# One perceiver layer: the high and low parts of the first context scores waited for apart, and the last context block's values in three column parts

**Profile.** The page is one execution under the profiler, slowest core; times in us unless marked ns, Lnnn a source line. Parts: engine busy times, 40 slices in busy tenths (PEclk is TensorE's granted clock), DMA queues, the critical chain, the costliest instruction groups (busy, mean ns, idle before and its releaser), DMA issues.

```text
span 162.1 us, 2351 instructions
## 1 busy us (share of the span) xinstructions
PE 156.6 (97%) x794; PEld 107.9 (67%) x794; DVE 100.7 (62%) x196; ACT 84.2 (52%) x202; POOL 54.3 (33%) x54
## 2 busy tenths in 40 slices
PE   7999999999899999999999999999999988999993
PEld 2868887446456768766686776668576765445992
DVE  0486869985587595688787869777743316213332
ACT  3165558733125584683927658293757100898320
POOL 5100000669206442383573808357262301000000
PEclk9999999999999999999999999999999999999999
DMA  5999999999999999999999999999999930000001
GB/s 160 375 382 305 219 223 222 227 222 225 222 225 224 228 218 221 226 221 223 223 227 222 225 227 236 230 179 290 204 254 202 290 89 0 0 0 4 0 0 65
DMA packets 66443, 31.34 MB, mean 193 GB/s; under 512 B 23040, under 2 KB 64256, under 8 KB 66432
## 3 DMA queue, kind: packets, MB, share of 16 engines
q1 hardware_dynamic: 66288, 30.94, 95.2%
q10 hardware_dynamic: 144, 0.26, 0.7%
HBM read 25.43 MB, written 0.26 MB: 159 GB/s over the span
## 4 chain that ended last, share of the span: by engine, by line
PE 86%; issue 7%; DVE 2%; POOL 2%; ACT 1%; POOLq 0%; ACTq 0%
PE bank L450 18%; PE bank L606 8%; PE bank L402 7%; PE bank L497 6%; PE bank L466 6%; PE bank L468 6%; PE bank L467 6%; PE bank L548 4%; PE bank L565 3%; PE bank L382 3%; PE bank L390 3%; PE bank L506 2%; PE bank L629 2%; PE bank L627 2%; PE bank L396 2%
## 5 line engine op out<-in xcount | busy, mean ns | idle before, releaser
L357 POOL TENSOR_TENSOR wt_lo<-turned_split,wt_hi 128x512 fp32r<-128x512 f32 x40 | 50.4, 1280 | 67.0 <-ACT wt_hi L660 66.9
L660 ACT ACTIVATE wt_hi<-turned_split 128x512 fp32r<-128x512 f32 x40 | 24.7, 631 | 0.7 <-DVE turned_split L790 0.7
L790 DVE STREAM_TRANSPOSE turned_whole<-raw 128x512 f32<-128x512 f32 x34 | 22.5, 681 | 1.9 <-PE bank L450 1.8
L450 PE MATMUL bank<-turned_whole,xT_full 128*128 128x512 f32 x48 | 23.0, 594 | 0.1
L790 DVE STREAM_TRANSPOSE turned_split<-raw 128x512 f32<-128x512 f32 x34 | 22.5, 682 | 0.0
L731 ACT ACTIVATE p_sb<-bank,s_negmax 128x128 f32<-128x128 f32 x32 | 11.3, 366 | 19.6 <-DVE s_negmax L887 19.6
L466 PE MATMUL bank<-wt_hi,xT_hi 128*128 128x512 f32 x34 | 15.7, 462 | 0.0
L450 PE MATMUL bank<-turned_whole,aT_full 128*128 128x512 f32 x28 | 14.1, 592 | 0.0
L468 PE MATMUL bank<-wt_hi,xT_lo 128*128 128x512 f32 x34 | 13.4, 394 | 0.0
L467 PE MATMUL bank<-wt_lo,xT_hi 128*128 128x512 f32 x34 | 13.3, 392 | 0.0
L797 DVE TENSOR_TENSOR wt_lo<-bank,wt_hi 128x512 fp32r<-128x512 f32 x16 | 10.6, 686 | 4.4 <-ACT wt_hi L652 4.4
(11 more groups left out here) (126 smaller groups left out, 289.7 us busy)
## 6 DMA issues: line engine op xcount, KB each, us to landing
raw<-in_L_attn_w_qkv SPq DMA_DIRECT2D x36, 256.0 KB, 6.8
raw<-in_L_attn_w_dense SPq DMA_DIRECT2D x32, 256.0 KB, 6.2
raw<-in_ctx SPq DMA_DIRECT2D x3, 1024.0 KB, 9.5
ffn_wt<-in_L_attn_w_qkv SPq DMA_DIRECT2D x12, 256.0 KB, 7.0
raw<-in_ctx SPq DMA_DIRECT2D x4, 256.0 KB, 3.9
x_sb<-in_x ACTq DMA_DIRECT2D x1, 256.0 KB, 3.7
out<-raw SPq DMA_DIRECT2D x2, 128.0 KB, 1.8
ffn_wt<-in_L_ffn_W_gate SPq DMA_TRANSPOSE x1, 12.2
```

Of the source, the lines that this page charges most:

```text
L357: nc.gpsimd.tensor_tensor(wt_lo[:, n_split[u] % WT_SLOTS, :], turned(u), wt_hi[:, n_split[u] % WT_SLOTS, :].bitcast(F32), ALU.subtract).th ...
L450: nc.tensor.matmul(dst[:], full, turned(u), start=first, stop=False).then_inc(unit_used, 1)
L660: nc.scalar.activation(wt_hi[:, n_split[u] % WT_SLOTS, :], turned(u), ACT.Copy).then_inc(turned_hi_ready, 1)
L790: nc.vector.transpose(turned(u).rearrange("p (j b) -> p j b", b=32), part).then_inc(unit_turned, 1)
```

**Starting point.**

| what | before |
|---|---|
| median of 3 runs | 164.19 us (163.93 to 164.35) |
| the profiled execution's own time | 164.1 us |
| its span | 162.1 us |
| TensorE (PE) busy | 156.6 us, 97% |
| VectorE (DVE) busy | 100.7 us, 62% |
| ScalarE (ACT) busy | 84.2 us, 52% |
| GpSimd (POOL) busy | 54.3 us, 33% |
| chain that ended last, by engine | PE 86%, issue 7%, DVE 2%, POOL 2%, ACT 1% |

**Reference program.**

```python
x = x + _L0_xattn_ref(_layernorm(x), ctx_4096)      # x 1x128x512, ctx 1x2048x512
x = x + _L0_attn_ref(_layernorm(x), w_qkv, w_dense)  # w_qkv 6144x512, w_dense 512x4096
x = x + _L0_ffn_ref(_layernorm(x), W_gate, W_up, W_down)   # 1792 wide, silu(gate) * up

def _L0_xattn_ref(query, key):
    a = jnp.einsum('bqd,bkd->bqk', query, key)
    e = jax.nn.softmax(a, axis=-1)
    return jnp.einsum('bqk,bkd->bqd', e, key)
```

**Patch.** Three things are changed. In the first context block the product of high halves waits for the high half of its unit alone, and the wait for the low half stands ahead of the second product; the warm matmuls ahead of it are three instead of six. The values of the last context block come in parts of 256, 128 and 128 columns, each in a bank of its own, where before they came in two parts of 256. VectorE adds and takes statistics by these parts, with four sets of statistics of 128 columns instead of two of 256. As bank 5 now holds the third part, the first half of the second norm's transposes goes to bank 1.

```diff
-WARM_UP, WARM_FIRST, WARM_NORM, WARM_LAST = 7, 6, 6, 9
+WARM_UP, WARM_FIRST, WARM_NORM, WARM_LAST = 7, 3, 6, 9
...
+        x1_stats = sb("x1_stats", [P, 4, 6])
...
-        x_early, x_late = bank[7], bank[3:5]
-        norm_bank = [[bank[7], bank[6]], [bank[5], bank[6]], [bank[5], bank[6]]]
+        x_early, x_late = bank[7], bank[3:6]
+        norm_bank = [[bank[7], bank[6]], [bank[1], bank[6]], [bank[5], bank[6]]]
+        LATE_PARTS = [slice(0, D // 2), slice(D // 2, 3 * D // 4), slice(3 * D // 4, D)]
...
-                wait_unit_ready(pe, u)
+                if b != 0:
+                    wait_unit_ready(pe, u)
...
+                    if b == 0:
+                        pe.wait_ge(hi_ready, u + 1)
                     nc.tensor.matmul(dst[:], hi, w_hi, start=first, stop=False)
+                    if b == 0:
+                        pe.wait_ge(lo_ready, u + 1)
                     nc.tensor.matmul(dst[:], hi, w_lo, start=False, stop=False)
...
             def late_values(b):
                 pe.wait_ge(x_pT_copied, b + 1)
-                for n in range(2):
-                    s = slice(n * D // 2, (n + 1) * D // 2)
+                for n, s in enumerate(LATE_PARTS):
                     for t in range(TB):
                         mm = nc.tensor.matmul(x_late[n][:, s], xpT_sb[:, b, t * P:(t + 1) * P], raw[:, b, t, s],
                                               start=(t == 0), stop=(t == TB - 1))
...
-            for n in range(2):
-                s = slice(n * D // 2, (n + 1) * D // 2)
+            for n, s in enumerate(LATE_PARTS):
                 dve.wait_ge(x_pv_done, NCTX + n)
                 link(nc.vector.scalar_tensor_tensor(out=x1_sb[:, s], in0=x_late[n][:, s], scalar=x_scale[:, 1:2],
                                                     in1=x1_sb[:, s], op0=ALU.mult, op1=ALU.add))
-                half_stats(1, n, x1_sb)
+                for k in ((0, 1), (2,), (3,))[n]:
+                    nc.vector.bn_stats(x1_stats[:, k, :], x1_sb[:, k * D // 4:(k + 1) * D // 4]).then_inc(dve_done, 1)
+                    chain[0] += 1
             dve.wait_ge(dve_done, chain[0])
-            link(nc.vector.bn_aggr(mv[:, 1, :], stats[:, 1, :, :]))
+            link(nc.vector.bn_aggr(mv[:, 1, :], x1_stats[:]))
```

More of the change, by code:

```diff
@@ L305, in _ @@
                 if old is not None and old < NCTX:
-                    sp.wait_ge(x_pv_done, old + 1 if old < NCTX - 1 else NCTX + 1)
+                    sp.wait_ge(x_pv_done, old + 1 if old < NCTX - 1 else NCTX - 1 + len(LATE_PARTS))
                 elif old is not None:
@@ L319, in _ @@
                     sp.dma_start(part, quadrant_src(kind, i, q)).then_inc(raw_landed[slot], 16)
-            sp.wait_ge(x_pv_done, NCTX + 1)
+            sp.wait_ge(x_pv_done, NCTX - 1 + len(LATE_PARTS))
             wait_block_turned(sp, EARLY_BLOCKS - 1)
```

**Effect.** New time over old: 0.998, so close to no change.

| what | before | after |
|---|---|---|
| median of 10 runs each, run in turn | 164.20 us (163.93 to 164.40) | 163.85 us (163.56 to 164.26) |
| ratio after / before | | 0.998, 95% interval 0.9971 to 0.9988 |
| the profiled execution's own time, its span | 164.1 us, 162.1 us | 163.82 us, 161.8 us |
| PE, DVE busy | 156.6 us, 100.7 us | 155.0 us, 101.2 us |
| chain that ended last | PE 86%, issue 7%, DVE 2% | PE 81%, issue 7%, DVE 3%, DMA 2% |

The kernel became 0.35 us faster, 0.12% to 0.29% by the interval. The smaller share of PE in the chain isn't the gain: ahead of 8 us the chain of the second trace runs through the transfer of x and the first norm, where that of the first runs through TensorE's warm matmuls and transposes.

What follows compares the result with a forecast made beforehand. TensorE's order, held back by VectorE's results, was taken to bound the kernel to the end. Savings of 0.24 + 0.26 = 0.50 us, of which 0.45 should arrive, gave 163.75 us, range 163.2 to 164.3.

Steps and rivals of the forecast that it cites:

- one high product of about 0.24 us leaves the path: First context block: unit 1's high product runs before TensorE's wait for the second low half, saving about 0.24 us.
- the three warm matmuls taken away gain nothing themselves: Ahead of the first scores: dropping three warm matmuls, about 0.65 us, brings no gain of its own.
- their removal frees TensorE for the first high product: Ahead of the first scores: about 0.65 us fewer warm matmuls only let TensorE take the first high product.
- VectorE's work behind the last values gets 0.26 us shorter: Last context block: sum and statistics on 128 columns instead of 256 take 0.26 us less.
- a few hundredths: Last context block: possible cost, in us, of one more statistics set.
- VectorE has just finished the second part when the third comes: Last context block: second part available at about 41.0, needs some 0.7 us, just done by 41.85.
- 0.05 us is lost to waits of the later streams: Later streams: small waits of their own let 0.45 us of the 0.50 us arrive.
- The sum of 0.50 us: Whole kernel: 0.24 us from the first context block plus 0.26 us from the last block.
- its second term: Last context block: 0.26 us less VectorE work on the last values, as summed in the forecast.
- the unfounded deduction for the way to the end: Later streams: their small waits lower the expected gain from 0.50 to 0.45 us.
- The rival, narrow passes of the values held by weight loads of 0.19 us: Last context block: 16 passes of 128 columns take 1.3 us longer, time about 165.0 us; chance of slower 0.08.
- a pass of 128 columns takes half of one of 256: Last context block: 8 passes of 128 columns run in 1.06 us, so TensorE ends as before.

**Why the prediction was right, and where two of its steps were not.**

The main cause of the gain is the split of the wait in the first context block: it takes one product of about 0.24 us off TensorE's path behind VectorE's second low half. From VectorE's first low half to the last context block's values the kernel before takes 29.77 us and the changed one 29.51; with the split waits and three warm matmuls alone it is 29.50. Two kernels that differ by the split alone, both with the column parts and six warm matmuls, have 29.74 and 29.48 us there, and 164.13 and 163.76 us in time. The column parts bring the smaller share: from the start of those values to the transposes of the second norm 5.12 us become 4.97, with them alone 4.97 too. Together the traces give 0.26 + 0.15 = 0.41 us. The measured time fell by 0.35 us, from 164.20 to 163.85, with an interval of 0.20 to 0.48 us, so the two agree.

Point by point:

- The step that one high product of about 0.24 us leaves the path held. The next transposes start 1.84 us behind the start of VectorE's first low half where they started 2.08 us behind it, 0.24 us less, and at the last values 0.26 us have arrived, for the reason given. VectorE's four low halves take 2.48 us with and without the change, so their pace is fixed, and what counts is how many products still stand behind the second. A low half serves one product of this order, and only that one has to wait for it.
- The step that the three warm matmuls taken away gain nothing themselves held: taken away alone they gave 164.19 us against 164.19. That their removal frees TensorE for the first high product was true but not needed: with six of them back in the changed kernel the time was 163.76 us and the stage 29.48 us, no slower than with three. Six end at 9.39 there, and three products of 0.23 us behind them end at about 10.08; the second low half, let through at 9.94, finds them nearly done, where in the kernel before the third of them was only let start at 9.93.
- The step that VectorE's work behind the last values gets 0.26 us shorter was mis-sized: 0.15 us arrived. The sizes of the sum and of the statistics were nearly right, 0.36 us for 0.49 and 0.30 for 0.44 in the chain, 0.27 together. Two costs were set too low. The aggregation reads 24 numbers a row instead of 12 and its piece of the chain is 0.28 us for 0.22. And the values, in 24 passes instead of 16, occupy TensorE 3.52 us for 3.47, with the last sum starting 3.55 us behind their start instead of 3.49. So 0.27 - 0.06 - 0.06 = 0.15 us. For the first the prediction allowed "a few hundredths", for one more set of statistics where there are two more, and left them out of its sum; for the second it allowed nothing.
- The step that VectorE has just finished the second part when the third comes held. These rows of the changed kernel's timeline are VectorE on the first two parts (start us, us):

```profile
40.06 0.48 DVE L873 SCALAR_TENSOR_TENSOR x_sb<-bank,x_scale,x_sb 128x256 f32<-128x256 f32 x1 [1.04 <-PE bank L512]
40.58 0.49 DVE L876 BATCH_NORM_STATS2 x_stats<-x_sb 128x6 f32<-128x128 f32 x2
40.98 0.34 DVE L873 SCALAR_TENSOR_TENSOR x_sb<-bank,x_scale,x_sb 128x128 f32<-128x128 f32 x1
41.35 0.29 DVE L876 BATCH_NORM_STATS2 x_stats<-x_sb 128x6 f32<-128x128 f32 x1
```

  They end at 41.64, and the third part's sum starts at 41.78. A margin of 0.14 us is all that is left: the first part's 256 columns now need two statistics.
- The step that 0.05 us is lost to waits of the later streams was wrong. From the second norm's transposes to the last addition the traces of all seven kernels that were run have 115.93 to 115.95 us, also the one in which twelve warm matmuls pushed the first stage back by 1.12 us. In these traces a shift of either sign ahead of this point reaches the end whole. The sum of 0.50 us was too high by its second term, and the unfounded deduction for the way to the end gave back part of that by luck, so the 163.75 us forecast stands 0.10 us from the 163.85 measured, within the range.
- The rival, narrow passes of the values held by weight loads of 0.19 us, would have made the values 1.3 us longer. They are 0.05 us longer. That a pass of 128 columns takes half of one of 256 is right, but the row it was read from, 8 such passes of the self attention in 1.06 us, would as it stands give 0.13 us a pass against 0.23, and values 0.3 us longer. Such a row runs to the end of its last pass, which overlaps what comes next; the chain of the kernel before has the same kind of passes without the overlap:

```profile
110.53 0.89 PE bank L565 x8
```

  That is 0.11 us a pass, against 0.22 for the 16 of 256 columns in 3.47 us.

The sum on VectorE pays a fixed part whatever its width, and that is why quarters bring less than a rule of proportion would. This sum of PSUM and SBUF operands took 0.751 us for 512 columns, 0.484 for 256 and 0.343 for 128, which is 1.04 ns a column between the first two, 1.10 between the last two, and about 0.2 us of fixed cost. The Trainium skill, "VectorE: DVE Perf Modes", section on the TRN2 errata, says that each SBUF-source operation pays a fixed extra latency, so that many small tiles pay it many times; this trace agrees in that about 0.2 us stay at every width, but no run here shows where they come from. The Trainium skill, "Vector Engine (DVE) Microarchitecture Reference", section 5.2, gives 1.0417 ns a column for built-in operations of one and two sources, and the 1.04 ns between 512 and 256 columns are the same.

What the time could not show is the share of each half. The split waits and three warm matmuls alone gave a ratio of 0.9989 (0.9978 to 1.0) to the kernel before, the column parts alone 0.9993 (0.9985 to 1.0002), both with no change inside or at the edge of the interval. The shares rest on the traces, in which the stages repeat within 0.04 us.

**What to carry to other kernels.**

Where one engine hands over pieces at a fixed pace, put each wait directly ahead of the instruction that needs the piece, and count what still stands behind the last wait, not how early the first instruction could start. Cutting the last piece of a handover smaller saves only the width of that piece; count the operations that are added on both sides against it, here 0.12 us of 0.27. For effects of a few tenths of a microsecond, measure between marks inside the trace, behind the first transfers, since whole times move by as much from run to run.

**What was not expected of the hardware.**

- VectorE's first low half started anywhere from 8.46 to 9.01 us in the traces of the seven kernels, with the same work ahead of it. In the latest of them, that of the column parts alone, TensorE waited 0.40 us for a transfer of the first context block:

```profile
8.02 0.66 PE L398 MATMUL bank<-ident,raw 128*128 128x128 f32 x4 [0.40 <-DMA raw<-in_ctx]
```

  This scatter of 0.55 us is larger than the whole gain; against the kernel before's span of 162.1 us, single spans would have said a gain of 0.3 us for the change (161.8) and a loss of 0.2 us for the column parts alone (162.3).
- Float32 value passes of 128 columns cost next to nothing beyond their columns: in the changed kernel 16 of them and 8 of 256 took 3.52 us, where 16 of 256 took 3.47.
